# First FFN of an eight-core transformer block: roots as powers on GpSimd, zeroing behind the biases, projection weights in two transfers, other counts of filler products

**Profile.** How to read it: one execution, slowest core, us unless ns; L and a number is a source line. 1 busy time by engine, 2 the same in 40 slices (tenths; PEclk the granted TensorE clock), 3 DMA queues, 4 the chain that set the end, 5 groups by cost and what they waited for, 6 DMA issues and landing times. The chain is left out here.

```text
span 251.9 us, 7389 instructions; the slowest of 8 cores (247.3 to 251.9 us)
## 1 busy us (share of the span) xinstructions
PE 232.9 (92%) x2795; PEld 203.9 (81%) x2795; DVE 188.2 (75%) x525; ACT 157.9 (63%) x409; POOL 99.8 (40%) x263
## 2 busy tenths in 40 slices
PE   6885999899769999999999999999999999978995
PEld 2564997899647979999988989988979889757893
DVE  3784466757699699988879799788989798445443
ACT  2434483366729959948949948948948678322321
POOL 7172629100849565662338148469055001010000
PEclk9999799979999999999999999999999999997999
DMA  7999170000000000000000000000000000000001
GB/s 152 255 307 337 33 246 3 3 1 0 0 4 0 0 4 3 1 4 0 3 3 0 3 0 5 1 3 3 0 3 1 3 0 3 3 1 0 5 3 42
DMA packets 3218, 9.03 MB, mean 36 GB/s; under 512 B 496, under 2 KB 2416, under 8 KB 2800
## 3 DMA queue, kind: packets, MB, share of 16 engines
q1 hardware_dynamic: 3184, 8.58, 11.4%
HBM read 8.31 MB, written 0.26 MB: 34 GB/s over the span
## 5 line engine op out<-in xcount | busy, mean ns | idle before, releaser
L1112 ACT ACTIVATE a_prob<-a_prob,a_neg_max 128x1024 f32<-128x1024 f32 (+3 forms) x64 | 53.2, 836 | 25.9 <-DVE a_neg_max L1232 25.8
L1232 DVE CUSTOM_DVE_ANT_0 a_prob<-a_ring,dist,a_null_min 128x512 f32<-128x512 f32 (+1 forms) x64 | 44.7, 740 | 7.5 <-PE a_ring L970 7.0
L978 PE MATMUL a_ring<-ident,a_prob 128*128 128x128 f32 x320 | 42.9, 275 | 0.0
L996 PE MATMUL a_outT<-a_probT,a_v 128*64 128x128 f32 x640 | 38.9, 275 | 0.0
L996 PEld LDWEIGHTS a_outT<-a_probT,a_v 128*64 128x64 f32 x640 | 34.6, 137 | 4.2 <-issue 3.2
L978 PEld LDWEIGHTS a_ring<-ident,a_prob 128*128 128x128 f32 x320 | 35.5, 140 | 2.9 <-issue 1.7
L1105 ACT COPY a_probT<-a_ring 128x512 f32<-128x512 f32 (+1 forms) x56 | 27.6, 557 | 4.0 <-PE a_ring L978 3.9
L861 POOL TENSOR_TENSOR a_unit<-a_vectors,a_rnorm 128x512 f32<-128x512 f32 x22 | 22.5, 1043 | 17.0 <-DVEq L1285 15.9
L885 POOL TENSOR_TENSOR a_square<-a_vectors 128x512 f32<-128x512 f32 x21 | 22.4, 1083 | 9.4 <-DVE a_probT L1218 4.7
L1027 PE MATMUL a_ring<-wh,a_xh 128*128 128x256 f32 (+2 forms) x72 | 24.2, 336 | 0.0
L1218 DVE COPY a_probT<-a_ring 128x512 f32<-128x512 f32 (+1 forms) x40 | 22.2, 577 | 2.7 <-PE a_ring L978 2.4
(11 more groups left out here) (189 smaller groups left out, 468.2 us busy)
## 6 DMA issues: line engine op xcount, KB each, us to landing
w<-in_W SPq DMA_DIRECT2D x2, 2048.0 KB, 13.5
w_all<-in_w_qkv SPq DMA_DIRECT2D x1, 1728.0 KB, 21.5
x<-in_x SPq DMA_DIRECT2D x2, 256.0 KB, 4.1
wo<-in_w_out SPq DMA_DIRECT2D x1, 512.0 KB, 5.1
wqT<-in_w_qT SPq DMA_DIRECT2D x1, 512.0 KB, 6.4
dist<-in_dist SPq DMA_DIRECT2D x1, 512.0 KB, 8.3
out_x<-x SPq DMA_DIRECT2D x2, 128.0 KB, 1.9
small<-in_small SPq DMA_DIRECT2D x1, 69.5 KB, 3.9
```

The lines of the kernel that those rows point to most:

```text
L978: ins = nc.tensor.transpose(bank[:, P * (j % 4):P * (j % 4) + P], prob[t][:, h, P * j:P * j + P], ident[:, :])
L996: ins = nc.tensor.matmul(outT[own[h], P * t:P * t + P], v[pair % 3][:, j, own[h]], probT[t][:, h, P * j:P * j + P], start=(j == 0), stop=( ...
L1112: nc.scalar.activation(p, p, ACT.Exp, bias=neg_max[a][:, t, h:h + 1], scale=-1.0, accum_out=row_sum[a][:, t, h:h + 1]).then_inc(exp_done[t ...
L1232: nc.vector.tensor_tensor_reduce(out=prob[t][:, h, first:end], in0=bank[:, 0:end - first], in1=dist[:, N - wide(t) + first:N - wide(t) + e ...
```

**Starting point.**

- Time before (median of 3, lowest to highest): 252.35 us (252.16 to 253.36)
- The profiled execution's own time: 253.91 us
- Its span, slowest core (core 7) and all cores: 251.9 us (247.3 to 251.9)
- Busy over the span: PE, DVE, ACT, POOL: 92%, 75%, 63%, 40%
- Granted clock, core 7: 0 to 25.2, 25.2 to 31.5, 31.5 to 44 us: 1.00, 0.73, 1.00
- Granted clock at 25.2 to 31.5 us, cores 0 to 7: 1.00, 1.00, 0.73, 0.73, 1.00, 1.00, 0.73, 0.73
- PE busy in 6 to 12, 12 to 17, 17 to 22, 22 to 25.2 us (core 7): 5.23, 4.04, 4.14, 0.86 us
- DMA share and rate in 22 to 25.2 us (core 7): 0.93, 330 GB/s
- `w_qkv`: 1728 KB, issue to landing: 21.5 us

**Reference program.**

```python
# x: (4, 1024, 128); 16 heads of 64; FFN: 32 experts x 4 sets, inner size 32, groups of 32 tokens
x = x + 0.5 * ffn(layernorm(x))            # the stage that the change touches
x = x + attention(layernorm(x) * gamma)    # w_q, w_kv, null keys, ALiBi, causal softmax, w_out
x = x + 0.5 * ffn(layernorm(x))

def layernorm(x, eps=1e-05):
    m, v = mean(x, -1), var(x, -1)
    return (x - m) / sqrt(v + eps)

def ffn(x):
    grouped = x.reshape(b, s // 32, 32, d)
    logits = einsum('bntd,des->bntes', grouped, Wc) + bc + tie
    perm = (logits == max(logits, axis=-3))                 # one token of the group per expert
    permuted = einsum('bntd,bntes->bnesd', grouped, perm)
    inner = relu(einsum('bnesd,esdf->bnesf', permuted, W1) + b1)
    result = einsum('bnesf,esdf->bnesd', inner, W2) + b2
    return einsum('bnesd,bntes->bntd', result, perm)
```

**Modification.** The eight steps of the root on VectorE, for each part of the first FFN, become one power (-0.5) of 4 columns on GpSimd, as the second FFN has it for its own. VectorE measures the second part in one go. GpSimd writes the slopes of the heads ahead of the powers; it zeroes the first half of the relu's buffer (`hb1`, experts 0 to 15) as before, and the second half behind the null biases; ScalarE and VectorE wait for both halves at the relu. `w_qkv` is loaded in two transfers of 4 and 5 head pairs: the first where the whole was, the second when the first step of `second` is done, ahead of the other late transfers. Ahead of the first transposes there are 3 wide fillers instead of 4 and 2 + 3 narrow ones instead of 10 + 2; behind the first layer's first two blocks 2 instead of 4.

```diff
@@ ffn, GpSimd @@
             if opening:
                 opening["gpsimd"](pool)
-                pool.wait_ge(rstd_ready, PARTS)
+                nc.gpsimd.memset(powers[:, :], -0.5).then_inc(powers_made, 1)
+                pool.wait_ge(powers_made, 1)
+                for q in range(PARTS):
+                    pool.wait_ge(var_ready, q + 1)
+                    nc.gpsimd.tensor_tensor(rstd[:, part(q)], var[:, part(q)], powers[:, part(q)], ALU.pow).then_inc(rstd_ready, 1)
+                pool.wait_ge(z_ready[1], 2)
                 opening["gpsimd_later"](pool)
@@ ffn, TensorE @@
-                keep_clock_wide(nc, ident, ps[7][:, :], 4)
-            keep_clock(nc, ident, ps[7][:, 0:P], 10 if opening else 4)
+                keep_clock_wide(nc, ident, ps[7][:, :], 3)
+            keep_clock(nc, ident, ps[7][:, 0:P], 2 if opening else 4)
...
                 pe.wait_ge(rstd_ready, 1)
-                keep_clock(nc, ident, ps[7][:, 0:P], 2)
+                keep_clock(nc, ident, ps[7][:, 0:P], 3)
...
             first(0)
             first(1)
-            keep_clock(nc, ident, ps[7][:, 0:P], 4 if opening else 2)
+            keep_clock(nc, ident, ps[7][:, 0:P], 2)
             second_of(0)
@@ ffn, ScalarE and VectorE, ahead of the relus @@
-                act.wait_ge(zeroed, 1)
+                act.wait_ge(zeroed, 2)
...
-                dve.wait_ge(zeroed, 1)
+                dve.wait_ge(zeroed, 2)
@@ ffn, VectorE @@
-                nc.vector.tensor_scalar(var[:, part(q)], mv[:, part(q), 1], EPS, None, ALU.add).then_inc(chain[q], 1)
+                nc.vector.tensor_scalar(var[:, part(q)], mv[:, part(q), 1], EPS, None, ALU.add).then_inc(var_ready, 1)
...
                 measure(0, 0, SIZE)
                 aggregate_part(0)
                 variance(0)
-                root(0, 0)
-                root(0, 1)
-                root(0, 2)
                 opening["tokens"](dve, 1)
-                measure(1, 0, 2)
-                root(0, 3)
-                measure(1, 2, 2)
-                root(0, 4)
+                measure(1, 0, SIZE)
                 aggregate_part(1)
-                root(0, 5)
-                variance(1)
-                root(0, 6)
-                root(1, 0)
-                root(0, 7)
-                root(1, 1)
                 dve.wait_ge(rstd_ready, 1)
                 normalised(0, 0, 1)
-                root(1, 2)
+                variance(1)
                 normalised(0, 1, 1)
-                root(1, 3)
-                root(1, 4)
-                root(1, 5)
-                root(1, 6)
-                root(1, 7)
                 dve.wait_ge(rstd_ready, 2)
                 normalised(1, 0, 2)
@@ build @@
-            sp.dma_start(w_all[:, :, :, :], d["w_qkv"]).then_inc(qkv_loaded, 16)
+            sp.dma_start(w_all[:, 0:HALF, :, :], d["w_qkv"][:, 0:HALF, :, :]).then_inc(qkv_loaded, 16)
 
         def load_later(sp):
+            sp.dma_start(w_all[:, HALF:, :, :], d["w_qkv"][:, HALF:, :, :]).then_inc(qkv_later_loaded, 16)
             sp.dma_start(wo[:, :, :], d["w_out"]).then_inc(attention_loaded, 16)
...
-            nc.gpsimd.memset(hb1[:, :, :, :], 0.0).then_inc(hb_zeroed, 1)
-
-        def make_attention_constants(pool):
             for h, m in enumerate(slopes):
                 nc.gpsimd.memset(slope_neg[:, h:h + 1], float(-m))
                 ins = nc.gpsimd.memset(slope_inv[:, h // 2, h % 2:h % 2 + 1], float(1.0 / m))
             ins.then_inc(slopes_made, 1)
...
+            nc.gpsimd.memset(hb1[:, 0:NE // 2, :, :], 0.0).then_inc(hb_zeroed, 1)
...
                 nc.gpsimd.tensor_scalar(null_bias[:, h // 2, :, h % 2, :], null_dist[:, :, :], float(m), None, ALU.mult)
+            nc.gpsimd.memset(hb1[:, NE // 2:, :, :], 0.0).then_inc(hb_zeroed, 1)
@@ split_high, ScalarE: behind the key scales @@
+            act.wait_ge(qkv_later_loaded, 16)
             copy_high(1)
```

More of the change, by code:

```diff
@@ L49, in rsqrt @@
     done(nc.vector.scalar_tensor_tensor(out, tmp2, 5.0, out, ALU.add, ALU.mult))
[L52 to L67, removed]
 def newton_rsqrt(pool_ops, pool, step, out, v, tmp):
@@ L150, in ffn @@
         rstd = sb("rstd", [P, tiles])
-        tmp = sb("tmp", [P, tiles])
-        tmp2 = sb("tmp2", [P, tiles])
         powers = sb("powers", [P, tiles])
@@ L161, in ffn @@
         Rt = sb("Rt", [P, tiles, PER, P])
-        step = sem("step")
+        var_ready = sem("var_ready")
+        powers_made = sem("powers_made")
         if measured:
-            var_ready = sem("var_ready")
-            powers_made = sem("powers_made")
             mean_ready = sem("mean_ready")
@@ L481, in variance @@
                 nc.vector.tensor_scalar(nm[:, :], mv[:, part(q), 0], -1.0, None, ALU.mult).then_inc(nm_ready, 1)
-            def root(q, k):
-                dve.wait_ge(chain[q], 1).then_inc(chain[q], -1)
-                rsqrt_step(nc, k, rstd[:, part(q)], var[:, part(q)], tmp[:, part(q)], tmp2[:, part(q)]).then_inc(rstd_ready if k == 7 else chain[q], 1)
             def normalised(q, first, count):
@@ L1363, in build @@
     GROUP = NE
+    HALF = HP // 2
     with ExitStack() as ctx:
@@ L1410, in build @@
         qkv_loaded = sem("qkv_loaded")
+        qkv_later_loaded = sem("qkv_later_loaded")
         qkv_high = sem("qkv_high")
-        ident_zero = sem("ident_zero")
+        filled = sem("filled")
         ident_made = sem("ident_made")
         iota_done = sem("iota_done")
-        blk_step = sem("blk_step")
         null_reduced = sem("null_reduced")
@@ L1444, in make_constants @@
             nc.gpsimd.iota(tie_i[:, :], [[0, 4 * P // GROUP], [1, GROUP]], base=0, channel_multiplier=0).then_inc(iota_done, 1)
-            nc.gpsimd.memset(ident[:, :], 0.0).then_inc(ident_zero, 1)
-            pool.wait_ge(ident_zero, 1)
+            nc.gpsimd.memset(ident[:, :], 0.0).then_inc(filled, 1)
+            pool.wait_ge(filled, 1)
             nc.gpsimd.affine_select(out=ident[:, :], in_=ident[:, :], compare_op=ALU.not_equal, fill=1.0, base=0, pattern=[[-1, P]], channel_multiplier=1).then_inc(ident_made, 1)
-            nc.gpsimd.memset(hb1[:, :, :, :], 0.0).then_inc(hb_zeroed, 1)
-        def make_attention_constants(pool):
             for h, m in enumerate(slopes):
@@ L1454, in make_attention_constants @@
             ins.then_inc(slopes_made, 1)
[L1456 to L1459, removed]
+            nc.gpsimd.memset(hb1[:, 0:NE // 2, :, :], 0.0).then_inc(hb_zeroed, 1)
+        def make_attention_constants(pool):
+            nc.gpsimd.memset(blk[:, :], 1.0).then_inc(filled, 1)
+            pool.wait_ge(filled, 2)
+            nc.gpsimd.affine_select(out=blk[:, :], in_=blk[:, :], compare_op=ALU.is_ge, fill=0.0, base=0, pattern=[[-32, 4]], channel_multiplier=1).then_inc(filled, 1)
+            pool.wait_ge(filled, 3)
             nc.gpsimd.affine_select(out=blk[:, :], in_=blk[:, :], compare_op=ALU.is_ge, fill=0.0, base=31, pattern=[[32, 4]], channel_multiplier=-1)
@@ L1471, in make_attention_constants @@
             pool.wait_ge(null_step, 2)
-            for n, pairs in enumerate((slice(0, 4), slice(4, HP + 1))):
+            for n, pairs in enumerate((slice(0, HALF), slice(HALF, HP + 1))):
                 pool.wait_ge(qkv_high, n + 1)
@@ L1506, in split_high @@
                 nc.scalar.activation(key_scale[DH * h:DH * h + DH, :], slope_inv[DH * h:DH * h + DH, :, h], ACT.Copy, scale=scales[DH * h:DH * h + DH, 0:1])
+            act.wait_ge(qkv_later_loaded, 16)
             copy_high(1)
         def copy_high(n):
-            pairs = (slice(0, 4), slice(4, HP + 1))[n]
+            pairs = (slice(0, HALF), slice(HALF, HP + 1))[n]
             nc.scalar.copy(wh[:, pairs, :, :], w_all[:, pairs, :, :]).then_inc(qkv_high, 1)
```

**Estimate beforehand.** The first 40 us were taken as bound by one chain from tokens to the first FFN's end, with TensorE-filling attention behind; 1.4 + 0.2 = 1.6 us gain gave 250.8 us, range 248.8 to 252.6.

**Outcome.** New time over old: 0.9951, so close to no change.

The changed kernel took 252.32 us (median of 12 timed executions, 251.25 to 253.08). Against executions of the kernel before on the same chips the ratio is 0.9951, with a 95% interval of 0.9927 to 0.9975: 0.5% faster, or 1.2 us of 252.35. The kernel before took 254.15 us there (median of 12, one of them a slow execution of 284.35 us), so the changed kernel's 252.32 us is not to be set against the 252.35 us, the median of the first three of these twelve. The forecast was 250.8 us and 1.6 us of gain. The range held the time, and the way was the right one; but of the gain that the sum carried to the attention, 0.2 us arrived there on the mean of the cores.

A forecast was written before the change was run, and what follows sets the result against it.

The forecast's parts named there:

- the sum: Whole kernel: 1.4 us carried to the gather and first layer plus 0.2 us from the wait there, 1.6 us gain.
- within 0.5%: Whole kernel: the outcome that the time stays within 0.5% of the kernel before; chance 0.33.
- over 0.5%: Whole kernel: the outcome that the kernel gets faster by over 0.5%; chance 0.57.
- The root as a power: First FFN, first part: a 1.05 us power on GpSimd, free by about 5 us, gives the root at about 7.1, not 9.10.
- The gain ahead of the first layer: Chain before the first expert layer: VectorE's two tiles end at about 8.5 instead of 9.85 us; 1.4 us carried on.
- The zeroing and the late projection weights: First FFN and after: second half of zeroing ends before the first relu; late half's cast at about 34.7 us finds its weights.
- The wait inside the first layer: TensorE's 2.34 us "issue" wait, taken for instructions late behind transfers: may end sooner with half the projection weights gone; 0.2 us.
- The way to the other side: Before the transposes: fewer fillers idle TensorE about 3 us, clock halves, wait ends at its old moment; about 254 us; slower 0.10.

**Why the prediction was right about the front and wrong about the sum.**

The forecast was 250.8 us from a gain of 1.6 us: 1.4 ahead of the first expert layer and 0.2 from a shorter wait in it. The measured time was 252.32 us; against the kernel before on the same chips the gain is 1.2 us (0.49%, interval 0.25 to 0.73%). That lies just inside "within 0.5%", which had been given 0.33, and not in the favoured "over 0.5%". That the time fell into the range was in part luck: the step that failed ate nearly all that had been won ahead of it, and on the mean of the cores only 0.2 us of gain reached the attention.

**The root as a power: right.** It was taken as 1.05 us on an idle GpSimd, behind the variance. It took 1.02 us, and the root was there 1.18 us behind the variance, where the eight steps took 3.13.

**The gain ahead of the first layer: right in kind, too small.** It was put at 1.4 us; the first layer began at 19.87 instead of 21.90 us (means of 8 cores), so 2.0 us. The sum had VectorE's two tiles end 2.5 us behind the variance (5.97 to about 8.5 us); they ended 2.0 us behind it (5.33 to 7.33), and 3.72 us after the first statistics, for 5.60 before.

**The zeroing and the late projection weights: right.** The second half of the zeroing ended at 18.34 us and the relu that needs it began at 21.53. The late rounding was wanted at about 34.7 us and began at 34.68, with its weights landed at 27.63 + 4.9 = 32.5 us.

**The wait inside the first layer: wrong, and this is where the gain went.** The prediction saw that TensorE stands still there with nothing in the profile holding it ("issue") and took it, rightly, for instructions that come late behind the weights. It then counted 0.2 us of gain, because half of the projection weights had left the first burst. The wait grew instead, from 2.11 to 3.80 us (means of 8 cores), and TensorE went on at 24.57 us where it had gone on at 24.74. The attention began 0.2 us sooner on the mean of the cores, 0.9 us sooner on the latest one. This single row, "[2.34 <-issue]", asked for a rule of when its wait ends, and the prediction gave it a size without one.

**The main cause is that the fillers ahead of the first layer are also a distance in instructions.** Count TensorE's profile records in the order of their start, weight loads and semaphore records with them: the wait stands in front of record 443 in every kernel run here that has it. A 16 KB packet of instructions ends it, which is asked for about 256 records before, near record 190; the request leaves no record, and the place is worked out from the later packets, which come every 255 to 258 records. The change took eight filler products away, which are 32 records, so the request moved 32 records further into the work, from ahead of TensorE's wait for the second part's choice to behind it. The first layer came 2.03 us sooner and the request only 0.63. With the kernel before and only the fillers ahead of the transposes changed, the first layer began at the same time (21.80 against 21.90 us on the six cores whose clock stayed up) and the wait was 3.86 instead of 2.11 us; the kernel took 0.8% more time (0.5 to 1.1). With the changed kernel and eight fillers put behind the transposes, where TensorE waits for ScalarE anyway, the request came at 16.26 instead of 17.68 us, the wait was 1.62 us, and the ratio to the kernel before was 0.986 instead of 0.995. With the request back on its old place in the work the change gives 1.4%, of which it kept 0.5 as it was made.

**The rest of the wait is the weights.** With W2, its bias and the projection weights held back until the second gather, the packet started 0.64 us after record 190 and the wait was at most 0.3 us; in the changed kernel the packet started 4.5 us after it. With only the projection weights held back, the packet came 2.96 us after, TensorE went on at 23.12 us and the ratio was 0.989. Halving these weights did nothing for the wait: with the whole in one transfer TensorE went on at 24.37 us, with half at 24.57.

The block as the unit and the order of requests agree with the Trainium skill, "Runtime: NRT & Kernel Launch", section "Instruction fetch mechanics": instructions are refilled in 16 KiB blocks of 256, the next one while the current one is executed. The 22 packets of 16 KB agree, and so does their distance of 255 to 258 records. The same section calls the cost of crossing a block mostly hidden; here it was 0.4 to 4.2 us in the timelines of the two kernels' cores, and the measurement decides.

**The clock took a share that the sum did not have, but a small one.** With the longer wait all eight cores of the changed kernel were granted 0.50 to 0.55 of the clock in a stretch of 3 us between 22 and 28 us, where the kernel before had four cores at 0.58 to 0.79; with the wait at 1.62 us none left 1.00 there. The first 16 product records of the second layer took 3.21 us on a core at the lower level and 1.95 us at 2.4 GHz. Yet from the moment at which TensorE went on to the attention it was 20.5 us on the mean of the cores in the changed kernel, 20.5 us in the kernel before and 20.0 us in the one with the wait of 1.62 us. So the clock was worth about 0.5 us there, and it is not what sets the changed kernel apart from the one before, which has two fillers more in that stretch.

**The way to the other side was named in half.** The prediction feared that fewer fillers let the clock fall ahead of the transposes and that the wait ends at its old moment, for 254 us. The wait did end near its old moment, 24.57 against 24.74 us, but not because that moment is fixed: the request came 0.63 us sooner, and its packet started 4.50 instead of 3.88 us behind it. In the other kernels that waited there TensorE went on between 22.19 and 26.56 us, as request and transfers had it. The clock stayed at 1.00 on all cores in 6 to 20 us. With the eight steps kept and the fillers cut it fell to 0.50 on two of eight cores, in both kernels that had this, so the sooner roots are what kept it up here.

**What stays open.** Why a request is served after 3.4 us in one kernel and 4.5 in another, with the same transfers queued, was not settled: the records don't say which of the 16 DMA engines a packet is on. The Trainium skill, "DMA: Bandwidth & Descriptors", section "Queues, rings and completion order", has each engine finish a whole packet of one queue before it turns to the next; waits of some us behind the weights are in keeping with that, and no run here shows it apart. The timed gain (1.2 us) is larger than the 0.2 us by which the attention began sooner on the mean; in the profiled executions the attention of the latest core began 0.9 us sooner (45.76 for 46.63). In the other executions, too, the slowest core gained more than the mean of the cores: their spans are 249.3 us on the mean and 250.6 on the slowest core in the changed kernel (12 executions), 249.6 and 251.7 or 250.0 and 252.2 in the kernel before on two other chips (18 and 12). Why the slowest core gains more was not traced.

**What to carry to other kernels.**

A wait marked "issue" that stands behind the same count of an engine's records on all cores is a missing block of instructions: find the 16 KB packet that ends it, and the record about 256 earlier, near which it is asked for. Then every instruction ahead of that record, fillers too, is a means to move the request, and a good place for it is ahead of a wait and ahead of large transfers; taking fillers away can cost more than they did. When a chain ahead of such a wait is shortened, count as gain what the request moves and not what the work does: the request moved by -2.05, -0.63 and +1.31 us against the kernel before, and TensorE went on by -2.55, -0.17 and +1.82 us, so within about 0.5 us of it. And look at the granted clock behind the wait.

**What the runs showed of the hardware that was not expected.**

- TensorE's instruction block began to move 0.64 us after record 190, near which it is asked for, when the weights were held back, 3.0 us with W2 in them, and 3.4 to 4.6 us with W2 and projection weights (means over cores). In the kernel before and the changed one its own time was 0.9 to 1.8 us, and TensorE went on 0.9 to 1.6 us after its end.
- Eight filler products less (one of 512 columns and seven of 128) made a kernel 0.8% slower, and eight more of 128 columns made another 0.9% faster (0.9859 / 0.9951).
- With the fillers cut and the slower roots, the clock fell to 0.50 for 7 to 10 us on two of eight cores, and stayed at 1.00 on the six others, of the same program in the same execution.
